# A new order for the steps of sixteen overlapped heads on four engines

## The chip, the cores and the metric

One Trainium2 chip, all 8 cores, each with its own 256 rows of the output and no exchange between cores. The time is device microseconds of the slowest core. The engines of a core: PE (TensorE; PEld are its weight loads), DVE (VectorE), ACT (ScalarE), POOL (GpSimd), SP (SyncE, which starts the DMAs). Everything is float32.

## What is computed

```python
xn = layernorm(x)                                    # x: 4 x 512 x 256
q, k = l2norm(xn @ Wq), l2norm(xn @ Wk); v = xn @ Wv  # 16 heads of 128
q, k, v = (silu(causal_conv4(z)) for z in (q, k, v))
beta = sigmoid(xn @ Wb)
g = -exp(A_log) * softplus(xn @ Wfa @ Wfb + dt_bias)
# per token t and head:
#   S = S * exp(g_t);  err = v_t - k_t S;  S += beta_t k_t err;  o_t = q_t S
gate = xn @ Wga @ Wgb
s = (rmsnorm(o) * rms_scale * sigmoid(gate)) @ Wo
m = silu(routed_experts(xn, top 2 of 8) + shared_expert(xn))
out = x + s * m
```

## The kernel before

A core handles one sequence of 512 tokens, 4 tiles of 128, of which the last 2 are its output. The recurrence is done in chunks of 128 tokens. For each head the work falls into steps, each a small function named as in the order tables:

- projections and their norms: `q_proj`, `q_sum`, `f_proj`, `v_proj.0/.1`, `k_proj.0/.1`, `k_sum`, `gate_proj` on PE, with squares, logs and exponents on ACT, and `q_norm`, `k_norm`, the convolutions `conv.z.i`, `series` and `f_gap` on DVE;
- the decays: POOL's `series`, `gap`, `sums` and `tree`;
- the pair products, by 7 levels: PE's `pairs.l` (L526) fills `pair_p`; DVE's `keep_keys.l` (L999) and `keep_queries.l` (L1005) take the products out, `decay_kb.l` (L1016) and `decay_kq.l` (L1026) multiply KB and KQ by the level's decays, and only then may `pairs.l+1` run;
- the inverse of a triangular matrix T, by levels 1 to 6 behind the pairs: PE's `x.l` (L539) needs the masked pairs of level l (`pair_masked`) and T as `update.l-1` left it; ACT copies X (L805); PE's `update.l` (L556) needs X and the flipped T; DVE's `update.l` (L1040) subtracts it from T, and `flip.l` (L1055) transposes T into U;
- the recurrence over the 4 tiles: PE's `err.j` (L590), a copy on ACT (L823), PE's `state.j` (L596), DVE's `state.j` (L1068, L1071), PE's `rest.j` (L578), DVE's `rest.j` (L1060), PE's `err.j+1`; then `out.j` (L609, L611), `out_sum`, `out_norm`, `gate`.

Heads overlap by a software pipeline that is written out by hand. Each engine has one table, in which an entry such as `x.4@2` stands for "level 4 of x, of the head 2 ahead of this slot's". The function `run` goes through the table once per slot, and leaves out entries whose head does not exist. So in one slot one head is projected, another is paired and inverted (`@2`), another runs its recurrence (`@1`), and a fourth is normalised (`@0`). A wait on a semaphore holds everything behind it on its engine. The last 5 chunks of the experts come after attention; the first 9 ride in the last slots as steps named `chunk_*`, three at a time, under the head numbers 16 to 18.

The first slot follows from the largest number ahead; two slots run, then the routing of the experts, then the rest:

```python
FIRST = -max(int(entry.split("@")[1]) for entry in (PE_ORDER + ACT_ORDER + DVE_ORDER + POOL_ORDER).split())
OPENING, HEADS = range(FIRST, FIRST + 2), range(FIRST + 2, H + TURNS_LEFT)
```

Of the kernel before, what the change touches and what calls it, by code (L numbers as in the profile page):

```python
# [50 lines left out]


PE_ORDER = """
    k_proj.0@3 chunk_weight.0@3 update.6@1 k_proj.1@3 chunk_weight.2@3 pairs.1@2 chunk_weight.1@3 k_sum@3
    err.0@1 x.1@2 pairs.2@2 update.1@2 out_sum@0 state.0@1 x.2@2 pairs.3@2 update.2@2 chunk_gate.2@4
    rest.1@1 gate_proj@3 x.3@2 pairs.4@2 update.3@2 q_sum@4 chunk_gate.0@4 err.1@1 x.4@2 pairs.5@2
    chunk_up.2@4 state.1@1 v_proj.0@4 update.4@2 v_proj.1@4 chunk_up.0@4 pairs.6@2 x.5@2 rest.2@1
    chunk_gate.1@4 f_proj@4 turn_kb@2 err.2@1 chunk_up.1@4 update.5@2 state.2@1 query_pairs@3 out.2@1
    rest.3@1 q_proj@5 turn_v@3 x.6@2 err.3@1 turn@2 pairs.0@3 out.3@1"""
# [4 lines left out]
DVE_ORDER = """
    conv.2.2@3 conv.0.3@3 conv.2.3@3 keep_keys.0@2 decay_kb.0@2 keep_queries.0@2 decay_kq.0@2 start_u@2
    flip.0@2 keep_keys.1@2 decay_kb.1@2 keep_queries.1@2 decay_kq.1@2 chunk_hidden.2@3 series@3 k_norm@3
    keep_keys.2@2 decay_kb.2@2 update.1@2 decay_kq.2@2 keep_queries.2@2 flip.1@2 state.0@1 conv.1.1@3
    keep_keys.3@2 decay_kb.3@2 chunk_hidden.0@3 update.2@2 keep_queries.3@2 decay_kq.3@2 flip.2@2 rest.1@1
    conv.1.2@3 keep_keys.4@2 decay_kb.4@2 update.3@2 keep_queries.4@2 decay_kq.4@2 conv.1.3@3 q_norm@4
    flip.3@2 keep_keys.5@2 decay_kb.5@2 f_gap@3 decay_kq.5@2 chunk_hidden.1@3 keep_queries.5@2 update.4@2  # L70
    flip.4@2 state.1@1 decay_kb.6@2 decay_kq.6@2 out_norm@0 rest.2@1 gate@0 keys_beta@3 start_kq@3 state.2@1
    query_diag@3 update.5@2 rest.3@1 chunk_prod.0@4 chunk_prod.2@4 conv.0.1@4 conv.2.1@4 chunk_prod.1@4
    conv.0.2@4"""
# [1197 lines left out]
```

## Time and profile before

| | |
|---|---|
| three runs | 603.7, 604.57 and 607.46 us, median 604.57 us |
| profiled execution, core 7 (the slowest) | span 605.4 us, first to last instruction, which is also its time |
| spans of the 8 cores | 593.3 to 605.4 us |
| PE busy | 565.2 us, 93% |
| PE weight loads busy | 462.1 us, 76% |
| DVE busy | 469.0 us, 77% |
| ACT busy | 335.8 us, 55% |
| POOL busy | 176.5 us, 29% |

Busy shares are means over the whole span; PE's are of overlapping matmuls whose ends are modelled, so that the distance from one step's start to the next says more of what a step takes than its busy time. Matmuls of float32 appear in two passes each: a step of 4 matmuls has 8 records.

### The profile page before, as it was taken

What the parts mean: (1) busy time and instruction counts of PE and PEld (TensorE: products, weight loads), DVE (VectorE), ACT (ScalarE), POOL (GpSimd) and SP (SyncE); (2) the same over time, 40 slices, a digit from 0 to 9 for tenths busy, and PEclk for the clock granted to TensorE, in tenths of its full rate; (3) what the DMA queues carried; (4) which work ended last, traced back from release to release, by engine and by line L of the source; (5) the groups of instructions that cost most, each with busy time, mean ns of one, the idle gap of its engine ahead of it and who ended that gap; (6) DMA issues with size and microseconds to landing.
All of it is one profiled execution on the core that took longest, in us unless ns stands there. A gap on an engine that the chain in (4) does not pass through costs nothing. (4 is left out here: it accounts for less than half of the span.)

```text
span 605.4 us, 11291 instructions; the slowest of 8 cores (593.3 to 605.4 us)
## 1 busy us (share of the span) xinstructions
PE 565.2 (93%) x3756; PEld 462.1 (76%) x3756; DVE 469.0 (77%) x1059; ACT 335.8 (55%) x706; POOL 176.5 (29%) x197
## 2 busy tenths in 40 slices
...
DMA packets 14088, 22.84 MB, mean 38 GB/s; under 512 B 3664, under 2 KB 9392, under 8 KB 14032
## 3 DMA queue, kind: packets, MB, share of 16 engines
...
q14 instruction: 24, 0.20, 0.1%
...
## 5 line engine op out<-in xcount | busy, mean ns | idle before, releaser
L526 PE MATMUL pair_p<-KQ,KB 128*128 128x128 f32 (+3 forms) x896 | 121.6, 279 | 2.9 <-DVE KQ L1026 2.1
L526 PEld LDWEIGHTS pair_p<-KQ,KB 128*128 128x128 f32 (+1 forms) x896 | 106.7, 186 | 22.6 <-issue 18.1
L539 PE MATMUL solve_p<-T,pairT 128*128 128x64 f32 x640 | 87.4, 281 | 1.2 <-DVE T L1040 0.9
L539 PEld LDWEIGHTS solve_p<-T,pairT 128*128 128x128 f32 x640 | 80.2, 196 | 10.4 <-issue 8.4
L556 PEld LDWEIGHTS solve_p<-X,U 128*128 128x128 f32 x640 | 80.8, 195 | 6.8 <-issue 6.7
L805 ACT ACTIVATE X<-solve_p 128x256 f32<-128x256 f32 x96 | 36.6, 381 | 86.8 <-PE solve_p L539 85.2
L556 PE MATMUL solve_p<-X,U 128*128 128x64 f32 x640 | 81.9, 272 | 0.0
L379 POOL TENSOR_TENSOR f_fix<-f_series,f_fix 128x512 f32<-128x512 f32 x16 | 24.1, 1506 | 177.3 <-DVE f_fix L963 177.3
L394 POOL TENSOR_TENSOR tree<-tree 128x384 f32<-128x384 f32 (+2 forms) x96 | 63.0, 657 | 37.5 <-ACT tree L756 31.2
L999 DVE TENSOR_TENSOR pairT<-pair_p,masks 128x256 f32<-128x256 f32 x96 | 40.6, 423 | 31.8 <-PE pair_p L526 29.3
L1026 DVE TENSOR_TENSOR KQ<-KQ,tree 128x384 f32<-128x384 f32 x112 | 64.4, 575 | 0.0
L1016 DVE TENSOR_TENSOR KB<-KB,tree 128x256 f32<-128x256 f32 x112 | 56.0, 500 | 5.1 <-PE pair_p L526 5.0
L1055 DVE STREAM_TRANSPOSE U<-T 128x512 f32<-128x512 f32 x64 | 45.1, 704 | 0.6
L482 PE MATMUL proj<-xnT,weights 128*128 128x512 f32 x64 | 35.0, 635 | 4.0 <-DVE pad_q L938 4.0
L951 DVE SCALAR_TENSOR_TENSOR acc_v<-pad_v,par,acc_v 128x512 f32<-128x512 f32 x48 | 35.9, 749 | 2.5 <-ACT acc_v L749 2.4
L362 POOL TENSOR_SCALAR f_series<-f_exp 128x512 f32<-128x512 f32 x16 | 17.1, 1068 | 70.8 <-ACT f_exp L729 70.7
L1040 DVE TENSOR_TENSOR T<-T,solve_p 128x256 f32<-128x256 f32 x80 | 33.3, 416 | 4.7 <-PE solve_p L556 1.5
L951 DVE SCALAR_TENSOR_TENSOR acc_k<-pad_k,par,acc_k 128x512 f32<-128x512 f32 x48 | 35.3, 736 | 1.0 <-ACT acc_k L749 0.8
L468 PE MATMUL proj<-xnT,weights 128*128 128x512 f32 x64 | 35.6, 645 | 0.0
L1005 DVE COPY_PREDICATED AqT<-masks_u,pair_p 128x128 f32<-128x128 uint32 x96 | 32.4, 338 | 0.0
L373 POOL TENSOR_TENSOR f_fix<-f_ln,f_series 128x512 f32<-128x512 f32 x16 | 20.4, 1276 | 36.5 <-DVE f_series L957 34.7
L578 PE MATMUL back_p<-state,KQ 128*128 128x128 f32 x96 | 21.8, 309 | 5.3 <-DVE state L1071 5.3
...
## 6 DMA issues: line engine op xcount, KB each, us to landing
...
```

Of the source, the lines that this page charges most:

```text
L394: pool.tensor_tensor(decays(n, l + 1).unsqueeze(2), of[:, :, 0:1], of[:, :, 1:2], ALU.mult).then_inc(s.tree_step, 1)
L468: last = pe.matmul(proj1[:, :], weight(n, HK + i), xnT[:, i, :], start=(i == 0), stop=(i == HK - 1))
L482: last = pe.matmul(proj0[:, :], weight(n, 2 * HK + i), xnT[:, i, :], start=(i == 0), stop=(i == HK - 1))
L526: last = pe.matmul(pair_p[rows, j, 0:64 * parts].rearrange("p (c s l) -> p c s l", c=parts, l=1 << l), KB[:, tokens(j)][:, rows], later, s ...
L539: last = pe.matmul(solve_p[:, j, 0:64].rearrange("p (s l) -> p s l", l=1 << l), pairT[:, n % 2, l, j, :], left(T[:, j:j + 1, :], l)[:, 0, ...
L556: last = pe.matmul(solve_p[:, j, 64:128].rearrange("p (s l) -> p s l", l=1 << l), U[:, n % 2, j, :], X[:, j, :].rearrange("p (s l) -> p s ...
L805: act.activation(X[rows, :, :], solve_p[rows, :, 0:64], ACT.Copy).then_inc(s.solve_drained, 1)
L951: dve.scalar_tensor_tensor(out=acc[:, :], in0=pad[:, i:i + cols], scalar=param(n, TAPS * z + i), in1=acc[:, :], op0=ALU.mult, op1=ALU.add) ...
L999: dve.tensor_tensor(right(pairT[:, n % 2, l, :, :], l), half(pair_p[:, :, :], 0, l), mask_of(masks, l, NT), ALU.mult).then_inc(s.pair_mask ...
L1016: dve.tensor_tensor(early, early, of[:, 0:S // (2 * L), 1:2].broadcast_to([P, S // (2 * L), L]), ALU.mult).then_inc(s.decay_step, 1)
L1026: dve.tensor_tensor(late, late, of[:, :, 0:1].broadcast_to([P, KQT * P // (2 * L), L]), ALU.mult).then_inc(s.decay_step, 1)
L1055: dve.transpose(other, mine).then_inc(s.flipped, 1)
```

## The change

The three tables of PE, ACT and DVE are replaced. POOL's and SP's instructions stay in the same order. Every step is still there once a head, with the same waits, the same buffers and the same shapes. What differs is the order inside a slot and for some steps the slot itself: `q_proj` goes from 5 heads ahead to 4; `k_proj`, `k_sum`, `k_square` and the convolutions `conv.0.3`, `conv.2.2` from 3 to 4; PE's `update.6` from 1 to 2; `keep_keys.0` and `keep_queries.0` from 2 to 3; `chunk_gate.2` and the `chunk_up` steps .1 and .2 from 4 to 3, `chunk_silu` and `chunk_prod` from 4 to 3, `chunk_hidden.2` from 3 to 2. The first slot is now -4 instead of -5, so the routing stands behind slot -3 instead of slot -4.

```diff
@@ -51,26 +51,26 @@
 PE_ORDER = """
-    k_proj.0@3 chunk_weight.0@3 update.6@1 k_proj.1@3 chunk_weight.2@3 pairs.1@2 chunk_weight.1@3 k_sum@3
...
+    err.0@1 chunk_gate.2@3 state.0@1 pairs.1@2 chunk_up.1@3 q_proj@4 chunk_up.2@3 x.1@2 rest.1@1
...
 ACT_ORDER = """
...
+    solved@1 err.0@1 f_exp@3 k_norm@3 f_log@3 tap.1@3 chunk_silu@3 x.1@2 err.1@1 out_copy@0 x.2@2
...
 DVE_ORDER = """
...
+    decay_kb.0@2 decay_kq.0@2 start_u@2 conv.2.3@3 chunk_hidden.2@2 state.0@1 flip.0@2 keep_keys.1@2
...
```

**Levels 3 to 5 on PE.** Before, in a slot in the middle: `x.3`, `pairs.4` (two rows), `update.3`, `q_sum`, `err.1`, `x.4`, `pairs.5`.

```order
L539 MATMUL solve_p<-T,pairT 128x64 x4
L526 MATMUL pair_p<-KQ,KB 128x64 x2
L526 MATMUL pair_p<-KQ,KB 128x128 x2
L556 MATMUL solve_p<-X,U 128x64 x4
L453 MATMUL ssq_p<-rnorm_q,ones 128x259
L590 MATMUL back_p<-rest,U 128x128
L539 MATMUL solve_p<-T,pairT 128x64 x4
L526 MATMUL pair_p<-KQ,KB 128x64 x2
L526 MATMUL pair_p<-KQ,KB 128x128 x2
```

After, the same stretch: `update.2`, `q_sum`, `x.3`, `pairs.4`, `rest.2`, `update.3`, `x.4`, `pairs.5`.

```order
L556 MATMUL solve_p<-X,U 128x64 x4
L453 MATMUL ssq_p<-rnorm_q,ones 128x259
L539 MATMUL solve_p<-T,pairT 128x64 x4
L526 MATMUL pair_p<-KQ,KB 128x64 x2
L526 MATMUL pair_p<-KQ,KB 128x128 x2
L578 MATMUL back_p<-state,KQ 128x128
L556 MATMUL solve_p<-X,U 128x64 x4
L539 MATMUL solve_p<-T,pairT 128x64 x4
L526 MATMUL pair_p<-KQ,KB 128x64 x2
L526 MATMUL pair_p<-KQ,KB 128x128 x2
```

Between `update.3` and `x.4` stood `q_sum` and an `err`, and now nothing; `q_sum` is ahead of `x.3`.

**Level 2 on PE.** Before: `pairs.2`, `update.1`, `out_sum`, `state.0`, `x.2`, `pairs.3`.

```order
L526 MATMUL pair_p<-KQ,KB 128x64 x2
L526 MATMUL pair_p<-KQ,KB 128x128 x2
L556 MATMUL solve_p<-X,U 128x64 x4
L621 MATMUL o_p<-o_sq,ones 128x256
L596 MATMUL back_p<-err,KB_tok 128x128
L539 MATMUL solve_p<-T,pairT 128x64 x4
L526 MATMUL pair_p<-KQ,KB 128x64 x2
L526 MATMUL pair_p<-KQ,KB 128x128 x2
```

After, from the start of a slot: `err.0`, `state.0`, `pairs.1`, `q_proj`, `x.1`, `rest.1`, `pairs.2`, `update.1`, `err.1`, `x.2`.

```order
L590 MATMUL back_p<-V_tok,U 128x128
L596 MATMUL back_p<-err,KB_tok 128x128
L526 MATMUL pair_p<-KQ,KB 128x64 x2
L526 MATMUL pair_p<-KQ,KB 128x128 x2
L443 MATMUL proj<-xnT,weights 128x259 x2
L539 MATMUL solve_p<-T,pairT 128x64 x4
L578 MATMUL back_p<-state,KQ 128x128
L526 MATMUL pair_p<-KQ,KB 128x64 x2
L526 MATMUL pair_p<-KQ,KB 128x128 x2
L556 MATMUL solve_p<-X,U 128x64 x4
L590 MATMUL back_p<-rest,U 128x128
L539 MATMUL solve_p<-T,pairT 128x64 x4
```

Between `update.1` and `x.2` `out_sum` and `state.0` gave place to `err.1` alone, and `state.0` is now right behind `err.0`, where before five rows stood between them.

**Levels 3 and 4 on DVE.** Before: `update.2`, `keep_queries.3`, `decay_kq.3`, `flip.2`, `rest.1`, a convolution of k, `keep_keys.4`, `decay_kb.4`, `update.3`, and so on.

```order
L1040 TENSOR_TENSOR T<-T,solve_p 128x64x4
L1005 COPY_PREDICATED AqT<-masks_u,pair_p 128x16x8
L1026 TENSOR_TENSOR KQ<-KQ,tree 128x48x8
L1055 STREAM_TRANSPOSE U<-T 128x512
L1060 TENSOR_TENSOR rest<-V_tok,back_p 128x128
L951 SCALAR_TENSOR_TENSOR acc_k<-pad_k,par,acc_k 128x512
L999 TENSOR_TENSOR pairT<-pair_p,masks 128x16x16
L1016 TENSOR_TENSOR KB<-KB,tree 128x16x16
L1040 TENSOR_TENSOR T<-T,solve_p 128x32x8
L1005 COPY_PREDICATED AqT<-masks_u,pair_p 128x8x16
```

After: `update.2`, `state.1`, `decay_kq.3`, `flip.2`, a convolution, `f_gap`, `decay_kb.4`, `keep_keys.4`, `rest.2`, `keep_queries.4`, `update.3`, `decay_kq.4`.

```order
L1040 TENSOR_TENSOR T<-T,solve_p 128x64x4
L1071 SCALAR_TENSOR_TENSOR state<-state,tile_decay,back_p 128x128
L1026 TENSOR_TENSOR KQ<-KQ,tree 128x48x8
L1055 STREAM_TRANSPOSE U<-T 128x512
L951 SCALAR_TENSOR_TENSOR acc_k<-pad_k,par,acc_k 128x512
L963 SCALAR_TENSOR_TENSOR f_fix<-f_exp,f_fix 128x512
L1016 TENSOR_TENSOR KB<-KB,tree 128x16x16
L999 TENSOR_TENSOR pairT<-pair_p,masks 128x16x16
L1060 TENSOR_TENSOR rest<-V_tok,back_p 128x128
L1005 COPY_PREDICATED AqT<-masks_u,pair_p 128x8x16
L1040 TENSOR_TENSOR T<-T,solve_p 128x32x8
L1026 TENSOR_TENSOR KQ<-KQ,tree 128x24x16
```

`f_gap` (L963) has moved here from level 5, and `keep_queries.4` now goes ahead of `update.3`.

## Rows read from the trace of the kernel before

**Rows 1.** The cores' spans and mean granted clock (two of eight).
```profile
core 1: 593.3 us, clock 0.979
...
core 7: 605.4 us, clock 0.959
```

**Rows 2.** Busy time by stretch: length, each engine's busy time (instructions), clock, DMA share, GB/s.
```profile
30.00:45.00 15.00, 8.88 (x13) 3.48 (x14) 7.76 (x20) 6.55 (x11) 3.24 (x4) 0.51 0.10 35
...
296.60:326.60 30.00, 29.59 (x218) 24.71 (x217) 27.50 (x62) 19.65 (x42) 10.62 (x13) 1.00 0.09 28
...
515.00:530.00 15.00, 15.00 (x81) 14.36 (x82) 7.43 (x19) 2.31 (x6) 0.00 (x0) 0.65 0.01 2
```

**Rows 3.** Start of U, once a head: duration min/median/max, first and last start.
```profile
L1035 DVE TENSOR_TENSOR U<-ident,pairT x16: 671/676/680, 56.8 to 506.4; 128x512 f32<-128x512 f32 x16
```

**Rows 4.** Timeline of PE, levels 3 and 4 of one head: start, time, line.
```profile
303.23 1.11 PE L526 MATMUL pair_p<-KQ,KB 128*128 128x64 f32 x8
304.18 1.00 PE L556 MATMUL solve_p<-X,U 128*128 128x64 f32 x8
305.02 0.44 PE L578 MATMUL back_p<-state,KQ 128*128 128x128 f32 x2
305.30 0.60 PE L489 MATMUL proj<-gaT,weights 128*128 128x256 f32 x2
305.79 1.08 PE L539 MATMUL solve_p<-T,pairT 128*128 128x64 f32 x8
306.70 1.11 PE L526 MATMUL pair_p<-KQ,KB 128*128 128x64 f32 x8
```

**Rows 5.** Timeline of DVE: k_norm, level 3 and what follows, f_gap.
```profile
300.28 0.69 DVE L944 TENSOR_TENSOR pad_k<-proj,rnorm_k 128x512 f32<-128x512 f32 x1 [0.21 <-ACT rnorm_k L707]
...
304.38 0.42 DVE L999 TENSOR_TENSOR pairT<-pair_p,masks 128x256 f32<-128x256 f32 x1
304.72 0.41 DVE L1016 TENSOR_TENSOR KB<-KB,tree 128x256 f32<-128x256 f32 x1
305.22 0.42 DVE L1040 TENSOR_TENSOR T<-T,solve_p 128x256 f32<-128x256 f32 x1
305.56 0.28 DVE L1005 COPY_PREDICATED AqT<-masks_u,pair_p 128x128 f32<-128x128 uint32 x1
305.76 0.55 DVE L1026 TENSOR_TENSOR KQ<-KQ,tree 128x384 f32<-128x384 f32 x1
306.23 0.70 DVE L1055 STREAM_TRANSPOSE U<-T 128x512 f32<-128x512 f32 x1
306.86 0.25 DVE L1060 TENSOR_TENSOR rest<-V_tok,back_p 128x128 f32<-128x128 f32 x1
307.03 0.73 DVE L951 SCALAR_TENSOR_TENSOR acc_k<-pad_k,par,acc_k 128x512 f32<-128x512 f32 x1
...
311.99 0.68 DVE L963 SCALAR_TENSOR_TENSOR f_fix<-f_exp,f_fix 128x512 f32<-128x512 f32 x1
```

**Rows 6.** Timeline of PE and ACT at the end of a slot: err and its copy.
```profile
320.07 0.49 PE L578 MATMUL back_p<-state,KQ 128*128 128x128 f32 x2 [0.41 <-DVE state L1071]
...
322.40 0.49 PE L590 MATMUL back_p<-rest,U 128*128 128x128 f32 x2
...
322.93 0.28 ACT L823 ACTIVATE err<-back_p 128x128 f32<-128x128 f32 x1 [0.37 <-PE back_p L590]
```

**Rows 7.** Timeline of the opening: the routing, and head 0's level 1.
```profile
31.76 0.59 PE L431 MATMUL o_p<-ident,routed 128*8 128x128 f32 x2 [5.47 <-DVE routed L930]
...
56.94 1.17 PE L526 MATMUL pair_p<-KQ,KB 128*128 128x64 f32 x8 [1.44 <-DVE KQ L1026]
```

**Rows 8.** Timeline of DVE and POOL where they meet: KQ at levels 0 and 5.
```profile
83.95 1.31 POOL L365 TENSOR_TENSOR f_series<-f_series,f_exp 128x512 f32<-128x512 f32 x1
...
84.30 1.38 DVE L1026 TENSOR_TENSOR KQ<-KQ,tree 128x384 f32<-128x384 f32 x1
...
312.59 0.55 DVE L1026 TENSOR_TENSOR KQ<-KQ,tree 128x384 f32<-128x384 f32 x1
```

More of the change, by code:

```diff
@@ L53 @@
 PE_ORDER = """
-    k_proj.0@3 chunk_weight.0@3 update.6@1 k_proj.1@3 chunk_weight.2@3 pairs.1@2 chunk_weight.1@3 k_sum@3
[L55 to L58, printed above, removed]
@@ L59 @@
-    rest.3@1 q_proj@5 turn_v@3 x.6@2 err.3@1 turn@2 pairs.0@3 out.3@1"""
+    err.0@1 chunk_gate.2@3 state.0@1 pairs.1@2 chunk_up.1@3 q_proj@4 chunk_up.2@3 x.1@2 rest.1@1
+    pairs.2@2 update.1@2 chunk_weight.0@3 err.1@1 x.2@2 gate_proj@3 pairs.3@2 state.1@1 update.2@2
+    q_sum@4 x.3@2 pairs.4@2 rest.2@1 chunk_gate.0@4 update.3@2 x.4@2 pairs.5@2 err.2@1 f_proj@4
+    v_proj.0@4 chunk_weight.1@3 update.4@2 state.2@1 out_sum@0 pairs.6@2 x.5@2 turn_kb@2 update.5@2
+    rest.3@1 v_proj.1@4 chunk_up.0@4 query_pairs@3 k_proj.0@4 turn@2 turn_v@3 x.6@2 k_proj.1@4
@@ L60 @@
+    chunk_weight.2@3 err.3@1 pairs.0@3 k_sum@4 update.6@2 out.2@1 chunk_gate.1@4 out.3@1"""
 ACT_ORDER = """
-    out_square@0 f_exp@3 k_square@3 f_log@3 solved@1 k_norm@3 x.1@2 out_copy@0 q_square@4 err.0@1 tap.1@3
-    x.2@2 out_norm@0 x.3@2 q_norm@4 err.1@1 x.4@2 silu@3 keep_top@2 x.5@2 query_top@2 decay@3 kb_tok@2
-    err.2@1 tap.0@4 v_copy@4 tap.2@4 f_relu@4 chunk_silu@4 f_abs@4 v_tok@3 err.3@1 turned@2 x.6@2"""
+    solved@1 err.0@1 f_exp@3 k_norm@3 f_log@3 tap.1@3 chunk_silu@3 x.1@2 err.1@1 out_copy@0 x.2@2
@@ L64 @@
+    q_square@4 q_norm@4 x.3@2 silu@3 x.4@2 err.2@1 out_square@0 f_abs@4 tap.0@4 keep_top@2 query_top@2
+    x.5@2 decay@3 kb_tok@2 f_relu@4 v_copy@4 out_norm@0 tap.2@4 turned@2 v_tok@3 x.6@2 k_square@4 err.3@1"""
 DVE_ORDER = """
-    conv.2.2@3 conv.0.3@3 conv.2.3@3 keep_keys.0@2 decay_kb.0@2 keep_queries.0@2 decay_kq.0@2 start_u@2
-    flip.0@2 keep_keys.1@2 decay_kb.1@2 keep_queries.1@2 decay_kq.1@2 chunk_hidden.2@3 series@3 k_norm@3
-    keep_keys.2@2 decay_kb.2@2 update.1@2 decay_kq.2@2 keep_queries.2@2 flip.1@2 state.0@1 conv.1.1@3
@@ L68 @@
[L68 to L72, printed above, removed]
@@ L73 @@
-    conv.0.2@4"""
+    decay_kb.0@2 decay_kq.0@2 start_u@2 conv.2.3@3 chunk_hidden.2@2 state.0@1 flip.0@2 keep_keys.1@2
+    k_norm@3 keep_queries.1@2 decay_kb.1@2 decay_kq.1@2 conv.1.1@3 chunk_prod.0@3 chunk_prod.1@3 rest.1@1
+    conv.1.2@3 keep_keys.2@2 decay_kb.2@2 keep_queries.2@2 update.1@2 decay_kq.2@2 chunk_hidden.0@3
+    flip.1@2 series@3 decay_kb.3@2 keep_keys.3@2 keep_queries.3@2 update.2@2 state.1@1 decay_kq.3@2
+    flip.2@2 conv.1.3@3 f_gap@3 decay_kb.4@2 keep_keys.4@2 rest.2@1 keep_queries.4@2 update.3@2
```

4 lines of the change are left out of this document (added).

## The prediction

> **What bounds the kernel now.** I read the cores first, then the busy time by stretch, then the timeline of one slot, engine by engine. The cores show that the slowest, core 7, had a mean clock of 0.959 over 605.4 us and core 1 of 0.979 over 593.3 us [rows 1]: 605.4 x 0.041 = 24.8 us against 593.3 x 0.021 = 12.5 us lost to a lower clock, and that difference, 12.3 us, is the whole difference of the spans (12.1 us). So apart from the clock all cores take the same. The low clock lies in the opening (0.51 from 30 to 45 us) and, on core 7, in the drain (0.65 from 515 to 530 us); in the middle it is 1.00 [rows 2].
>
> The middle is regular. The start of U stands once in every slot, 16 times from 56.8 to 506.4 us [rows 3], so a slot takes 449.6 / 15 = 29.97 us. In it PE is busy for 29.59 us of 30 and DVE for 27.50 us [rows 2]: both are nearly full, and a wait on PE lengthens the slot by all of itself. The timeline of one level says how long steps take on PE, from start to start: pairs 0.95 us, update 0.84, rest 0.28, gate_proj 0.49, x 0.91 [rows 4].
>
> The loop that matters runs between PE and DVE. DVE takes up a level's products 1.15 us after PE has begun on them (303.23 to 304.38), and PE's update 1.04 us after its start (304.18 to 305.22). In DVE, from start to start or by their own length: keep_keys 0.34, decay_kb 0.41, update 0.42, keep_queries 0.20, decay_kq 0.47, flip 0.63, rest 0.17, a convolution 0.73, f_gap 0.68, k_norm 0.69 [rows 4, 5]. DVE's update ended at 305.64 and x.3 began at 305.79, so about 0.1 us goes between an end and the next engine's start. Nothing waited there, because rest and gate_proj, 0.77 us together, stood on PE between update and x. That cover is what I follow through the new order.
>
> **What goes away.** The chain of the recurrence had one wait in each slot, behind the last state: PE stood for 0.41 us by the row, nearer 0.55 with the weight load [rows 6]. In the new order the steps of err, rest and state are further apart there, and update.5, v_proj.1, query_pairs and k_proj stand between rest.3 and err.3. I take 0.55 us off each slot.
>
> **What comes in, by places.** Each is the time to the moment at which the last producer is done, less the PE work that stands in between.
>
> 1. x.4, right behind update.3. With nothing in between, the least is 1.04 + 0.42 + 0.1 = 1.56 us from update.3 to x.4, where update.3 itself takes 0.84: a wait of 0.7 us whatever else happens. DVE makes it longer. From the end of its update.2 to the end of its update.3 it now runs state 0.3, decay_kq 0.47, flip 0.63, convolution 0.73, f_gap 0.68, decay_kb 0.41, keep_keys 0.34, rest 0.17, keep_queries 0.20 and update 0.42, together 4.35 us. PE in the same time needs 0.1 + x.3 0.91 + pairs.4 0.95 + rest.2 0.28 + update.3 0.84 = 3.1 us. The difference is 1.25, and as DVE's rows overlap by up to 0.08 each I take 1.2 us. Ends: 0.7 and 1.4.
>
> 2. x.2, behind update.1 and one err (0.26). The least wait is 1.56 - 0.84 - 0.26 = 0.45. DVE, between decay_kq.1 (which releases pairs.2) and the end of update.1, runs two convolutions 1.46, rest 0.17, keep_keys 0.34, decay_kb 0.41, keep_queries 0.20 and update 0.42, 3.0 us; PE has 0.95 + 0.84 + 0.26 = 2.05. I take 0.9 us. Ends: 0.45 and 1.0.
>
> 3. state.0, right behind err.0. PE's err to the start of ACT's copy took 0.53, the copy 0.28 [rows 6], and 0.1 behind it: 0.9 us, of which the err itself covers 0.33. I take 0.55 us. Ends: 0.4 and 0.7.
>
> 4. pairs.2. Its DVE work is now keep_keys, k_norm, keep_queries, decay_kb, decay_kq: 1.15 + 0.34 + 0.69 + 0.20 + 0.41 + 0.55 + 0.1 = 3.45 us behind pairs.1, while PE has pairs.1 0.95, q_proj 0.9 (twice the passes of gate_proj), x.1 0.91 and rest.1 0.28, 3.05 us. I take 0.4 us. Ends: 0 and 0.6, since k_norm waits itself for ACT, where it now follows two other steps.
>
> 5. x.3 and turn_kb. Behind update.2 stands q_sum alone (0.49), which leaves about 0.1 us of 1.56; turn_kb comes one x behind pairs.6, which is about 0.2 us less than DVE's decay_kb.6 needs. I take 0.3 us together. Ends: 0 and 0.6.
>
> What is hidden: state.1 to rest.3 and the ends of the inverse (x.6, update.6, solved). Between x.6 and update.6 stand k_proj.1, err.3, pairs.0 and k_sum, over 2.5 us, more than the copies on ACT; between update.6 and err.0 the two outs, 0.9 us, about as long as the copy of the solution. If that cover went it would cost a few tenths more. The step k_proj, moved a slot ahead, needs f_relu from ACT, which by the order there is just in time.
>
> A slot so takes 3.35 us more and 0.55 us less: 2.8 us longer, 32.8 us. Thirteen slots are of this kind (those in which three or four heads overlap, from slot -1 to slot 11): 13 x 2.8 = 36 us. Slot -2 has no recurrence to fill it but the same x.2 and x.4: 2 us. In slots 12 and 13 q_proj, q_sum and then k_proj are gone, and with them the cover of x.1 and x.3, while chunks give some back: 4 us together. Slots 14 and 15 are the recurrence and chunks as before: 0.
>
> **The opening.** Before, the routing stood ahead of head 0's k_proj and ended at 32.3 us, and pairs.1 of head 0 began at 56.94 [rows 7]. Now the k chain of head 0 comes before the routing, and the routing stands between pairs.0 and pairs.1. Its 5.5 us of waiting [rows 7] is not saved, only moved; what is saved is that two heads' chains of squares, logs and exponents overlap more. I can bound that only: nothing, or the 8 us of a chain that starts earlier. I take 4 us.
>
> **The sum.** 36 + 2 + 4 - 4 = 38 us. Against the profiled execution that is 605.4 + 38 = 643.4; the median of the runs, 604.57, is 0.8 us below that execution's span, so 643 us.
>
> **Rivals.**
>
> *Only the bare waits.* DVE catches up while PE stands, since it had 2.5 us free in a slot, and only the structural parts are paid: 0.7 + 0.45 + 0.4 - 0.55 = 1.0 us a slot, 15 us in 15 slots, less 4: 616 us. For it: three of my five waits are computed with DVE full. Against: in places 1 and 2 the DVE rows really stand in a line behind the same release. Between this and the forecast lie 625 to 630 us. Chance 0.17.
>
> *The opening gains more than the slots lose (faster).* Before, PE was busy for only 8.88 us of 15 from 30 to 45 us, at a clock of 0.51 [rows 2]. If the whole k chain of head 0 came 8 us earlier, and the waits inside a slot came to no more than the 0.55 us that goes, the time would be 604.6 - 8 = 597 us. It decides at a wait of x.4 and x.2 together below 0.4 us, and they come to at least 1.15 [rows 4, 5]. A page of the Trainium skill points to the same side: Perfetto Trace Analysis, "Identifying the Most-Contended Engine", says that the busy share of matmuls is no measure of headroom and that the share of weight loads is; by it PE has 5.3 us of 30 free (24.71 of 30 in weight loads [rows 2]), and waits could be paid out of that. The distances from start to start say otherwise, as the steps follow one another without such a gap [rows 4]. Chance 0.06.
>
> *DVE and POOL collide.* KQ at level 0 took 1.38 us while POOL's series ran, and KQ at level 5 took 0.55 [rows 8]. In the new ACT order f_exp comes later against DVE's level 1, and POOL's series falls on decay_kb.1 or decay_kq.1, on the way to pairs.2. At 1.38 - 0.55 = 0.8 us a slot that is 11 us more: 654 us. The Trainium skill, SBUF — State Buffer, "SBUF: two separate sides", has it that a DVE instruction with two SBUF inputs and a GpSimd one exclude each other for a whole instruction; the trace agrees at level 0. Chance 0.07.
>
> *The clock falls in the middle.* PE would stand for a tenth of each slot. The clock was low behind a stretch in which PE often waited, and 1.00 where it was busy 29.59 of 30 us [rows 2]. A fall like core 7's costs 15 x 0.35 = 5.3 us in the stretch from 515 to 530 us alone [rows 2]; three or more of them give 660 us and over. Chance 0.06.
>
> *No difference.* The order on each engine changes, but PE is bound by its content and the waits find other cover: within 1% (about what a measurement of this kernel can tell from no change). Chance 0.03.
>
> *The forecast*, 632 to 655 us, has 0.61.
>
> **Range and chances.** The ends of the five places give 1.55 to 4.3 us a slot, less 0.55: 1.0 to 3.75, so 13 to 49 us in the thirteen slots, and with the opening at 0 to -8 and the drain 616 to 658 us. The range is 615 to 658: it holds the forecast, the bare waits and the collision, 0.85, less some of their tails. Faster by over 1%: 0.06; within 1%: 0.03; slower by over 1%: 0.91.
>
> **What would show it.** The start of U should stand 32.8 us apart instead of 29.97 (32 to 33.6). PE's busy time should stay near 29 us a slot, and its idle time appear ahead of L539, released by T of DVE's L1040, twice in a slot, ahead of L596 released by ACT's err L823, and ahead of L526 released by DVE's KQ L1026. The wait of L578 for DVE's state should be gone. Head 0's second pairs should begin at about 53 us. I am wrong if U stands less than 30.5 us apart, or if DVE turns out idle while PE waits for it; then the waits were covered by something that the order doesn't show.

## The result: 657 us, slower by 8.6%

The changed kernel took 657.12 us (median of 4 runs, 656.95 to 658.32), the kernel before 604.13 us on the same chip (4 runs, 603.11 to 607.46). The ratio is 1.086, with a 95% interval of 1.0797 to 1.0923. The forecast was 643 us with a range of 615 to 658. The sign and the mechanism held. The size fell 14 us short: 657 us lies above the 632 to 655 us to which the forecast itself gave 0.61, and inside the range by 1 us. Now and then an execution of this program shows all cores of a die at a lower clock and takes some per cent longer; the ratios leave such executions out.

**The cores**, slowest and one of the faster ones, with the same columns as [rows 1]:

```profile
core 0: 642.4 us, clock 0.967
...
core 5: 655.2 us, clock 0.944
```

The span times the mean clock takes the low clock out of a core's time, roughly: it assumes that everything slows down with PE. The eight cores before give 579 to 581 us, the eight after 618 to 622 us. So about 40 us of the difference are there at full clock on every core. Core 5 adds another part: by the same product it lost 655.2 x 0.056 = 36.7 us to the low clock, where the slowest core before lost 24.8 us.

**The start of U**, once a head, against [rows 3]:

```profile
L1035 DVE TENSOR_TENSOR U<-ident,pairT x16: 679/682/685, 53.6 to 554.6; 128x512 f32<-128x512 f32 x16
```

That is 501.0 / 15 = 33.4 us a slot instead of 29.97. From one U to the next it is 32.7 us in most slots, 34.4 us in three of the middle on this core, and 41.2 us in the first (30.0 to 30.8 us on the six cores whose clock was low for a shorter time there).

**Busy time by stretch** on core 5, against [rows 2]: the opening, slot -2, one slot in the middle, and the stretch in which core 7 was slow before.

```profile
30.00:45.00 15.00, 10.08 (x25) 4.94 (x25) 8.00 (x15) 11.22 (x20) 8.32 (x11) 0.66 0.16 47
47.00:81.00 34.00, 26.91 (x113) 24.51 (x113) 21.94 (x68) 10.64 (x20) 5.99 (x5) 0.53 0.14 54
324.50:357.20 32.70, 30.45 (x220) 24.99 (x218) 26.63 (x62) 19.71 (x42) 9.76 (x12) 1.00 0.09 26
515.00:530.00 15.00, 13.70 (x95) 10.34 (x94) 12.25 (x27) 10.27 (x22) 5.64 (x9) 1.00 0.01 1
```

In the middle both PE and DVE now have time to spare at a full clock (2.2 and 6.1 us a slot, where it was 0.4 and 2.5 in 30 us). Neither engine is the bound any more; the loop between them is. Slot -2 ran at a clock of 0.53.

**The waits of PE** on core 5 from 150 to 470 us (what waited, for what: us in total, times, longest):

```profile
PE solve_p L539 <- DVE T L1040: 13.4, 19, 0.9
PE back_p L596 <- ACT err L823: 3.7, 10, 0.4
PE pair_p L526 <- DVE KQ L1026: 1.9, 10, 0.2
```

These are the three waits that the forecast named, and the one of L578 for DVE's state [rows 6] is gone. Now one slot in the order of time, on PE (start, time, line, idle time before it), from `err.0` to `pairs.5`:

```profile
325.51 0.39 PE L590 MATMUL back_p<-V_tok,U 128*128 128x128 f32 x2
326.26 0.49 PE L596 MATMUL back_p<-err,KB_tok 128*128 128x128 f32 x2 [0.37 <-ACT err L823]
...
329.20 0.44 PE L578 MATMUL back_p<-state,KQ 128*128 128x128 f32 x2
329.83 1.16 PE L526 MATMUL pair_p<-KQ,KB 128*128 128x64 f32 x8 [0.19 <-DVE KQ L1026]
...
331.67 0.44 PE L590 MATMUL back_p<-rest,U 128*128 128x128 f32 x2
332.64 1.08 PE L539 MATMUL solve_p<-T,pairT 128*128 128x64 f32 x8 [0.54 <-DVE T L1040]
...
338.86 1.00 PE L556 MATMUL solve_p<-X,U 128*128 128x64 f32 x8
340.76 1.08 PE L539 MATMUL solve_p<-T,pairT 128*128 128x64 f32 x8 [0.89 <-DVE T L1040]
341.67 1.11 PE L526 MATMUL pair_p<-KQ,KB 128*128 128x64 f32 x8
```

The brackets show a little less than what is lost, so something has to be added to each. `update.3` shows 1.00 us, but the next step used to follow 0.84 us behind its start [rows 4], so the true stop before `x.4` is 340.76 - 338.86 - 0.84 = 1.06 us, of which the row calls 0.89 idle. That is also why PE's busy time rose by nearly 1 us a slot though its work is the same: behind each wait, a tail that was overlapped now shows. In the same way `x.2` stands 332.64 - 331.67 - 0.26 = 0.71 us, `pairs.2` 0.35 us, `state.0` 0.5 us.

DVE on the way to `x.4`, with POOL's two rows that fall into it:

```profile
335.13 0.64 DVE L1016 TENSOR_TENSOR KB<-KB,tree 128x256 f32<-128x256 f32 x1 [0.98 <-PE pair_p L526]
...
336.23 0.41 DVE L1040 TENSOR_TENSOR T<-T,solve_p 128x256 f32<-128x256 f32 x1
...
338.54 0.68 DVE L963 SCALAR_TENSOR_TENSOR f_fix<-f_exp,f_fix 128x512 f32<-128x512 f32 x1
339.14 0.41 DVE L1016 TENSOR_TENSOR KB<-KB,tree 128x256 f32<-128x256 f32 x1
...
340.21 0.41 DVE L1040 TENSOR_TENSOR T<-T,solve_p 128x256 f32<-128x256 f32 x1
```

```profile
334.23 1.26 POOL L373 TENSOR_TENSOR f_fix<-f_ln,f_series 128x512 f32<-128x512 f32 x1 [5.44 <-DVE f_series L957]
...
339.30 1.39 POOL L379 TENSOR_TENSOR f_fix<-f_series,f_fix 128x512 f32<-128x512 f32 x1 [3.80 <-DVE f_fix L963]
```

DVE went from 336.23 to 340.21, 3.98 us between two updates, without a wait, while PE's `update.3` had begun at 338.86 and would have allowed DVE's at 339.90. Those 0.31 us are DVE's queue; the other 0.75 us of the stop are the bare distance from `update.3` to `x.4`, 1.6 us less 0.84.

**The opening**, against [rows 7]:

```profile
52.96 0.59 PE L431 MATMUL o_p<-ident,routed 128*8 128x128 f32 x2 [5.46 <-DVE routed L930]
53.78 1.11 PE L526 MATMUL pair_p<-KQ,KB 128*128 128x64 f32 x4 [0.23 <-DVE KQ L1026]
```

The routing waits for as long as before, and head 0's `pairs.1` begins 3.2 us earlier. (The view ends inside this step, so it shows 4 of its 8 matmuls.)

**The clock.** Means over 40 equal slices of the span, tenths:

```profile
PEclk9975599999999999999999999999999999998599
```

The single falls in the middle are too short for a slice. On core 5 they begin 17.6 to 17.8 us behind the start of a slot, three times; on core 1 twice and on the six others four times each, in the same place. On every core the next fall comes one slot or six slots behind the last. One shows in the rows behind `x.4`, in the slot from 192.1 us:

```profile
208.34 1.08 PE L539 MATMUL solve_p<-T,pairT 128*128 128x64 f32 x8 [0.89 <-DVE T L1040]
209.25 1.55 PE L526 MATMUL pair_p<-KQ,KB 128*128 128x64 f32 x8
210.60 0.63 PE L590 MATMUL back_p<-rest,U 128*128 128x128 f32 x2
211.02 1.91 PE L461 MATMUL proj<-faT,weights 128*128 128x512 f32 x2
```

The same `pairs.5` takes 1.11 us in the slot shown above. Each fall costs 1.7 us: 34.4 us instead of 32.7. Before, core 5's slots from 114 us on are 30.2 us long one after another, but for one of 29.8.

### The profile page after: what moved, and what is told of

Its sections match the earlier page's. It is cut to its first block and busy times, and to the rows that moved or that the text cites. A ratio compares the mean times of both kernels' runs of the same rounds, so it can differ in the third digit from the quotient of the medians.

```text
span 655.2 us, 11291 instructions; the slowest of 8 cores (641.5 to 655.2 us)
## 1 busy us (share of the span) xinstructions
PE 586.9 (90%) x3756; PEld 473.0 (72%) x3756; DVE 452.7 (69%) x1059; ACT 338.1 (52%) x706; POOL 162.3 (25%) x197
## 5 line engine op out<-in xcount | busy, mean ns | idle before, releaser
L526 PE MATMUL pair_p<-KQ,KB 128*128 128x128 f32 (+3 forms) x896 | 125.2, 284 | 3.1 <-DVE KQ L1026 3.0
L526 PEld LDWEIGHTS pair_p<-KQ,KB 128*128 128x128 f32 (+1 forms) x896 | 110.2, 191 | 13.3 <-DVE KQ L1026 6.7
L539 PE MATMUL solve_p<-T,pairT 128*128 128x64 f32 x640 | 88.7, 283 | 25.2 <-DVE T L1040 22.9
L539 PEld LDWEIGHTS solve_p<-T,pairT 128*128 128x128 f32 x640 | 82.0, 198 | 38.8 <-issue 22.4
L556 PE MATMUL solve_p<-X,U 128*128 128x64 f32 x640 | 84.6, 277 | 2.5 <-ACT X L805 0.2
L394 POOL TENSOR_TENSOR tree<-tree 128x384 f32<-128x384 f32 (+2 forms) x96 | 51.5, 536 | 128.4 <-ACT tree L756 122.1
L1016 DVE TENSOR_TENSOR KB<-KB,tree 128x256 f32<-128x256 f32 x112 | 51.8, 462 | 23.1 <-PE pair_p L526 23.0
L1026 DVE TENSOR_TENSOR KQ<-KQ,tree 128x384 f32<-128x384 f32 x112 | 62.2, 555 | 0.0
L805 ACT ACTIVATE X<-solve_p 128x256 f32<-128x256 f32 x96 | 36.8, 383 | 48.2 <-PE solve_p L539 47.4
L823 ACT ACTIVATE err<-back_p 128x128 f32<-128x128 f32 x64 | 17.7, 276 | 61.2 <-PE back_p L590 60.9
L362 POOL TENSOR_SCALAR f_series<-f_exp 128x512 f32<-128x512 f32 x16 | 10.3, 645 | 109.4 <-ACT f_exp L729 109.4
L379 POOL TENSOR_TENSOR f_fix<-f_series,f_fix 128x512 f32<-128x512 f32 x16 | 22.0, 1377 | 60.2 <-DVE f_fix L963 60.2
```

The source lines that it names most:

```text
L394: pool.tensor_tensor(decays(n, l + 1).unsqueeze(2), of[:, :, 0:1], of[:, :, 1:2], ALU.mult).then_inc(s.tree_step, 1)
L526: last = pe.matmul(pair_p[rows, j, 0:64 * parts].rearrange("p (c s l) -> p c s l", c=parts, l=1 << l), KB[:, tokens(j)][:, rows], later, s ...
L539: last = pe.matmul(solve_p[:, j, 0:64].rearrange("p (s l) -> p s l", l=1 << l), pairT[:, n % 2, l, j, :], left(T[:, j:j + 1, :], l)[:, 0, ...
L556: last = pe.matmul(solve_p[:, j, 64:128].rearrange("p (s l) -> p s l", l=1 << l), U[:, n % 2, j, :], X[:, j, :].rearrange("p (s l) -> p s ...
L805: act.activation(X[rows, :, :], solve_p[rows, :, 0:64], ACT.Copy).then_inc(s.solve_drained, 1)
L1016: dve.tensor_tensor(early, early, of[:, 0:S // (2 * L), 1:2].broadcast_to([P, S // (2 * L), L]), ALU.mult).then_inc(s.decay_step, 1)
```

## Experiments

In all of them "slot" is the distance from one U to the next in the middle where the clock was 1.00, unless a low clock is named. Each ratio is against the kernel before, on the same chip. The question after the result had two parts: is each wait worth what it shows, and where do the falls of the clock come from?

### f_gap back behind decay_kb.5

```diff
 DVE_ORDER
-    flip.2@2 conv.1.3@3 f_gap@3 decay_kb.4@2 ... decay_kb.5@2 keep_queries.5@2
+    flip.2@2 conv.1.3@3 decay_kb.4@2 ... decay_kb.5@2 f_gap@3 keep_queries.5@2
```

> The changed kernel with one step of DVE moved: f_gap goes from level 4 back to level 5. Theory A (each wait is the distance of one producer chain, and several chains run close behind one another): in the changed kernel DVE's update.3 started 0.31 us later than PE's update.3 allowed, so removing f_gap's 0.60 us from its way gives back only 0.31 us a slot; 32.69 becomes 32.4 us a slot, and 15 slots give 5 us: about 652 us. Rival B (DVE's queue is what x.4 waits for): the whole 0.60 us, 9 us: 648 us. Rival C (PE's content is the bound and the rest is the clock): no change, 657 us.

Measured: 649.38 us (648.45 to 649.86, 4 runs), ratio 1.0743 (1.0646 to 1.0839). The slot was 32.40 us, 0.29 shorter. With `f_gap` gone, the stop before `x.4` fell to what the bare distance demands:

```profile
259.85 1.07 PE L539 MATMUL solve_p<-T,pairT 128*128 128x64 f32 x8 [0.61 <-DVE T L1040]
```

0.29 us in 12 slots is 3.5 us, but the first and the last distance between two U grew by 0.7 and 1.2 us, so that 1.7 us are left. The time fell by 7.7 us, and most of that is the clock: the middle of all eight cores ran at 1.00 without a fall, and the three falls of core 5 had been 5.0 us. On average a core lost 14.9 us to the low clock, in the changed kernel 25.2 us. So with a stop shorter by 0.3 us the falls were gone as well, which no theory of this run had said. The edit also brought a collision: `decay_kq.5` now takes 1.65 us beside POOL's L379, and it cost the slot in the middle nothing. A collision counts only where it makes PE's next step wait longer.

### gate_proj between update.1 and x.2

```diff
 PE_ORDER
-    update.1@2 chunk_weight.0@3 err.1@1 x.2@2 gate_proj@3 pairs.3@2
+    update.1@2 chunk_weight.0@3 err.1@1 gate_proj@3 x.2@2 pairs.3@2
```

> The changed kernel with one step of PE moved: gate_proj goes from behind x.2 to ahead of it, where PE waited 0.7 us for DVE's update.1. Theory A: the 0.49 us of gate_proj falls into the wait, pairs.3 comes 0.49 us earlier, DVE was idle for 0.98 us there and can follow: 32.2 us a slot, 7 us less, about 650 us. Rival B (DVE's chain decides the slot wherever PE stands): 0 to 2 us less, since the wait shows up again at x.3 or x.4. Rival C (clock): 657 us.

Measured: 655.8 us (6 runs, 655.35 to 657.5 and one of 724.82 us with one die at a clock of 0.8), ratio 1.0859 (1.076 to 1.0958). The slot was 32.69 us, as in the changed kernel: missed. The wait at `x.2` went, and one at `x.3` took its place, since `decay_kb.3` ran into POOL:

```profile
322.54 1.27 POOL L373 TENSOR_TENSOR f_fix<-f_ln,f_series 128x512 f32<-128x512 f32 x1 [5.44 <-DVE f_series L957]
```

```profile
323.00 1.08 DVE L1016 TENSOR_TENSOR KB<-KB,tree 128x256 f32<-128x256 f32 x1 [0.54 <-PE pair_p L526]
```

```profile
325.09 1.08 PE L539 MATMUL solve_p<-T,pairT 128*128 128x64 f32 x8 [0.57 <-DVE T L1040]
```

The multiplication that takes 0.41 us by itself began while POOL was at work and ended at 324.08, 0.27 us behind POOL's row. In the changed kernel `decay_kb.3` met the same row later in its course, and took 0.64 us.

### state.0 behind pairs.1

```diff
 PE_ORDER
-    err.0@1 chunk_gate.2@3 state.0@1 pairs.1@2
+    err.0@1 chunk_gate.2@3 pairs.1@2 state.0@1
 ACT_ORDER
-    solved@1 err.0@1 f_exp@3 k_norm@3 f_log@3
+    solved@1 err.0@1 k_norm@3 f_exp@3 f_log@3
 DVE_ORDER
-    state.0@1 flip.0@2 keep_keys.1@2
+    flip.0@2 keep_keys.1@2 state.0@1
```

> The changed kernel with state.0 behind pairs.1 on PE, DVE's state.0 behind keep_keys.1, and ACT's k_norm ahead of f_exp (without that k_norm would hold pairs.2 where it is). Theory A: PE no longer waits for the copy of err.0, pairs.1 comes 0.75 us earlier and pairs.2 0.55 us: 32.1 us a slot, 8 us less, about 649 us. Rival B: DVE or ACT becomes late elsewhere, 0 to 3 us less. Rival C (clock): 657 us.

Measured: 711.3 us (704.72 to 714.09, 6 runs), ratio 1.1792 (1.1709 to 1.1875). The cover did take the wait of `state.0` away, and the slot still grew to 33.4 us. The later `f_exp` put POOL's series on `decay_kq.1`:

```profile
279.20 1.31 POOL L365 TENSOR_TENSOR f_series<-f_series,f_exp 128x512 f32<-128x512 f32 x1
279.32 1.61 DVE L1026 TENSOR_TENSOR KQ<-KQ,tree 128x384 f32<-128x384 f32 x1
...
280.99 1.16 PE L526 MATMUL pair_p<-KQ,KB 128*128 128x64 f32 x8 [1.53 <-DVE KQ L1026]
```

1.61 us instead of 0.54 us, and it stands on the way to `pairs.2`, which now waits 1.53 us. The time is worse than the slot says, and that is the clock, on core 5 from 200 to 480 us:

```profile
200.00:480.00 280.00, 256.97 (x1667) 215.06 (x1667) 214.43 (x469) 150.28 (x322) 74.55 (x89) 0.90 0.07 23
```

Span times clock is 615 to 622 us, no more than the changed kernel's, although the undisturbed slot is longer: where the clock is low only PE is slower, part of its waits vanish in its longer steps, and the product then takes off too much. It is a good measure only where little of a span is at the low clock. Most of the falls here begin 6.6 to 8.0 us into the slot, just behind the wait of `pairs.2`, and last for 7 to 24 us; three cores also have falls of 3.4 us at 19 to 21 us.

### The three together

The diffs of the three above, in one kernel.

> The three edits of the runs ahead together, in the changed kernel. Theory A: the waits add up, 0.31 + 0.49 + 0.55 = 1.35 us: 31.35 us a slot, 20 us less, about 637 us. If the falls of the clock in the middle (1.7 us each, 3 to 5 on a core of the changed kernel and none before) come from the waits, fewer of them are left, and it is up to 5 us less again: 632. Rival B (one chain through DVE decides, so that single gains do not add): 645 to 650 us.

Measured: 734.92 us (724.3 to 790.99, 5 runs), ratio 1.2093 (1.1962 to 1.2225). About half of the slots took 41.4 us, mostly at a low clock, and the shortest 34.0 us with one fall in each; none in the middle was free of it. An estimate for a slot at full clock is 34.0 - 1.7 = 32.3 us, less than the changed kernel's 32.69. So the slowest kernel of all isn't slow by its waits added up: `decay_kq.1` takes 1.62 us beside POOL as in the experiment ahead, and what it costs comes by way of the clock.

### The routing one slot earlier

```diff
-    OPENING, HEADS = range(FIRST, FIRST + 2), range(FIRST + 2, H + TURNS_LEFT)
+    OPENING, HEADS = range(FIRST, FIRST + 1), range(FIRST + 1, H + TURNS_LEFT)
```

> The changed kernel with one opening slot instead of two, so that the routing stands behind the first slot, where nearly the place of before is. The routing's wait on PE is not saved, 5.5 us either way. Theory A (the long low clock of the slowest cores in slot -2, which made that slot 41 us instead of 31, follows the waits of routing and opening at 36 to 53 us): with the routing early, the low clock lies in the opening, where PE waits anyway, and the slowest core gains 5 to 9 us: about 650 us. Rival (the clock falls somewhere in the opening whatever stands there, or PE's steps of two heads now overlap less): 655 to 660 us.

Measured: 657.53 us (654.73 to 658.91, 4 runs), ratio 1.0838 (1.0757 to 1.0919). No difference: slot -2 took 36.8 us instead of 41.2 us on core 5, but the low clock lay elsewhere in the opening, and a core lost 28.6 us to it on average. Where the routing stands made no difference that these runs can tell.

### The bare x.4 in the kernel before

```diff
 PE_ORDER (of before)
-    gate_proj@3 x.3@2 pairs.4@2 update.3@2 q_sum@4 chunk_gate.0@4 err.1@1 x.4@2
+    gate_proj@3 q_sum@4 x.3@2 pairs.4@2 chunk_gate.0@4 err.1@1 update.3@2 x.4@2
 DVE_ORDER (of before)
-    conv.1.2@3 keep_keys.4@2 ... decay_kb.5@2 f_gap@3 decay_kq.5@2
+    conv.1.2@3 f_gap@3 keep_keys.4@2 ... decay_kb.5@2 decay_kq.5@2
```

> The kernel before with one part of the change alone: q_sum goes ahead of x.3 and err.1 ahead of update.3, so that x.4 stands right behind update.3, and DVE's f_gap goes from level 5 to level 4. Theory A: x.4 can come 1.56 us behind update.3 at the earliest; with update.3 at 1.22 us behind a pairs.4 that is 0.49 us later than before, x.4 comes 0.7 us later than before: 30.7 us a slot, 15 slots: 11 us more, 615 us. Rival (the order changes but PE finds its time again, since nothing is added to its content): 604 us. If waits bring falls of the clock in the middle, each costs 1.7 us more.

Measured: 646.37 us (645.61 to 646.56, 4 runs), ratio 1.0654 (1.0593 to 1.0715). One of the five places, put into the kernel before, makes three quarters of the whole loss, but not by itself: a collision that the changed kernel doesn't have comes with it. The slots took 31.6 and 33.3 us in turn: 1.5 us more than the 30.16 of before, and 1.7 us for a fall of the clock in about every second one. The slot was to be 30.7 us; the rest is again POOL, this time its L379, which `f_gap` releases itself:

```profile
267.58 1.26 POOL L379 TENSOR_TENSOR f_fix<-f_series,f_fix 128x512 f32<-128x512 f32 x1 [7.02 <-DVE f_fix L963]
267.75 1.37 DVE L1016 TENSOR_TENSOR KB<-KB,tree 128x256 f32<-128x256 f32 x1
...
269.60 1.08 PE L539 MATMUL solve_p<-T,pairT 128*128 128x64 f32 x8 [1.29 <-DVE T L1040]
```

In the changed kernel `decay_kb.4` stands right behind `f_gap`, starts before POOL has taken the work up (339.14 against 339.30) and takes 0.41 us. Here `keep_keys.4` stands between them, POOL is first by 0.17 us, and it takes 1.37 us.

### q_proj ahead of rest.3 in the kernel before

```diff
 PE_ORDER (of before)
-    rest.3@1 q_proj@5 turn_v@3 x.6@2 err.3@1
+    q_proj@5 rest.3@1 turn_v@3 x.6@2 err.3@1
```

> The kernel before with q_proj ahead of rest.3 on PE, to cover the one wait of its slot (0.41 us by the row, about 0.55 with the weight load, for DVE's state behind the last state). Theory A: 0.45 to 0.55 us less a slot, 29.5 us, 7 us less: 597 us. Rival (DVE, busy 27.5 of 30 us, and its rest.3 coming 0.3 us later become the bound): 0 to 3 us less, 602 to 604 us.

Measured: 602.12 us (601.02 to 604.24, 10 runs) against 608.34 us (13 runs) on the same chip; ratio 0.9917 (0.9884 to 0.995). That is a small gain, under 1%, but clear of no change. Of the orders tried here only this one, and the last experiment that contains it, come out below the kernel before. The wait of [rows 6] is gone, as `q_proj` stands in it:

```profile
316.84 1.04 PE L443 MATMUL proj<-xnT,weights 128*128 128x259 f32 x4
317.71 0.38 PE L578 MATMUL back_p<-state,KQ 128*128 128x128 f32 x2
```

From the first U to the last it is 442.6 us instead of 449.6: 7.0 us less, 0.64 us in a slot in the middle and 0.47 us in the mean of 15. So the changed order's one gain was real, and could be had by moving one entry.

### state.0 behind pairs.1, with f_exp later still

```diff
 ACT_ORDER, PE and DVE as in "state.0 behind pairs.1"
-    err.0@1 k_norm@3 f_exp@3 f_log@3 tap.1@3 chunk_silu@3 x.1@2 err.1@1
+    err.0@1 k_norm@3 tap.1@3 f_exp@3 chunk_silu@3 x.1@2 f_log@3 err.1@1
```

> The changed kernel with state.0 behind pairs.1, as in e3_state, but with ACT's f_exp behind tap.1, so that POOL's series starts only after DVE's decay_kq.1. Theory D (e3 was slow because POOL's second instruction of series and DVE's decay_kq.1 held each other, 1.61 us instead of 0.54, and that wait on PE brought long stretches at the low clock): decay_kq.1 takes 0.54 us again, pairs.2 comes 0.5 us earlier than in the changed kernel, 32.1 us a slot, no falls of the clock behind pairs.2, those behind x.4 stay: about 649 us. Rival E (moving state.0 itself is what hurt): again near 711 us.

Measured: 699.12 us (698.72 to 699.63, 4 runs), ratio 1.1564 (1.149 to 1.1639); the undisturbed slot was 33.0 us. Missed by far: POOL's series left `decay_kq.1` (0.54 us again) and met `decay_kb.2` instead.

```profile
233.01 1.58 POOL L365 TENSOR_TENSOR f_series<-f_series,f_exp 128x512 f32<-128x512 f32 x1
```

```profile
233.72 1.15 DVE L1016 TENSOR_TENSOR KB<-KB,tree 128x256 f32<-128x256 f32 x1
```

```profile
235.54 1.08 PE L539 MATMUL solve_p<-T,pairT 128*128 128x64 f32 x8 [1.43 <-DVE T L1040]
```

The falls moved with the wait: most now begin 8.4 to 10.5 us into the slot, behind `x.2`.

### Four edits, with what the first runs had taught

The changed kernel with `f_gap` at level 5, `gate_proj` ahead of `x.2`, the last experiment's order around `state.0`, and `series` ahead of `flip.1` on DVE.

> The changed kernel with f_gap at level 5, gate_proj ahead of x.2, state.0 behind pairs.1 with f_exp late, and DVE's series ahead of flip.1, so that POOL's gap runs beside flip.1 and not beside decay_kb.3. Theory D: now the single gains add up, 0.3 + 0.5 + 0.5 us: 31.4 us a slot and no fall of the clock in the middle, 19 us from the slots and 7 us from the clock: about 631 us. Rival: a new meeting of POOL and DVE (f_gap at level 5 made decay_kq.5 1.64 us in e1_f_gap) brings a wait on PE over 1 us and with it low clock: 650 us or more.

Measured: 642.27 us (641.79 to 642.73, 4 runs), ratio 1.0624 (1.0568 to 1.0681); the slot was 32.31 us, not 31.4. The best of the versions of the changed order, and far from what its edits promise. `decay_kb.2` still takes 1.16 us beside POOL's L365, and `x.2` still waits:

```profile
283.27 1.16 DVE L1016 TENSOR_TENSOR KB<-KB,tree 128x256 f32<-128x256 f32 x1
```

```profile
285.11 1.08 PE L539 MATMUL solve_p<-T,pairT 128*128 128x64 f32 x8 [1.01 <-DVE T L1040]
```

No fall of the clock lay between 85 and 524 us on any core, although that stop is as long as the changed kernel's at `x.4` (1.1 us beyond the 0.49 us of `gate_proj`). So the length of one stop doesn't decide by itself.

### The stop filled with unread matmuls

```diff
@@ behind update.3 on PE @@
+                if l == 3:
+                    for _ in range(4):
+                        pe.matmul(turn_p[:, 0, :], ones[:, :], ident[:, :], start=True, stop=True)
```

> The changed kernel, with 4 matmuls of 128 x 128 put between update.3 and x.4, where PE waits 1.05 us; their result is read by nobody. All producers keep their times. Theory F (the clock falls behind that wait because PE stands): the slots keep their 32.7 us, the falls at 17.7 us into a slot are gone (3 to 5 on a core, 1.7 us each), the fastest cores come to 636 us from 642, the slowest to about 650 us, as its opening stays. Rival (the falls have another cause): 657 us, with falls as before. If the added work is in the way, slots grow by up to 0.2 us.

Measured: 647.09 us (640.3 to 648.04, 4 runs), ratio 1.0655 (1.0531 to 1.078). The matmuls are written where nothing reads them and lie in the stop between `update.3` and `x.4`; `x.4` begins as long behind `update.3` as it did (1.90 us):

```profile
258.77 1.00 PE L556 MATMUL solve_p<-X,U 128*128 128x64 f32 x8
259.61 1.11 PE L565 MATMUL turn_p<-ident,ones 128*128 128x128 f32 x8
260.67 1.08 PE L539 MATMUL solve_p<-T,pairT 128*128 128x64 f32 x8
```

```profile
200.00:480.00 280.00, 268.34 (x1927) 220.99 (x1926) 228.60 (x522) 168.61 (x360) 83.88 (x105) 1.00 0.07 25
```

The clock is 1.00 from 200 to 480 us, where the changed kernel has 0.98, and on all eight cores the slots in the middle are 32.7 us one and all. From the first U to the last it is 485.6 us, 36.0 more than before: this is what the new order costs there with no fall. The work and the other waits are the same, so it is the standing still at this place that brings the falls. The medians differ by 10 us, with a wide interval. A core with four falls was 7 us faster here (642.4 and 635.2 us on core 0), as 4 x 1.7 us says; of the slowest core's difference only 5 us are falls, and most of the rest is a shorter low clock in slot -2 (38.1 us instead of 41.2).

### series ahead of flip.1, with gate_proj ahead of x.2

```diff
 PE_ORDER as in "gate_proj between update.1 and x.2"; DVE_ORDER
-    flip.1@2 series@3 decay_kb.3@2
+    series@3 flip.1@2 decay_kb.3@2
```

> e2_gate_proj with one more edit: DVE's series ahead of flip.1, so that POOL's gap (1.26 us) has run by the time of decay_kb.3. Theory D (the 0.49 us of e2 was lost because decay_kb.3 was held by POOL's gap until it ended, 1.08 us instead of 0.41): decay_kb.3 takes 0.41 us, the slot is 32.2 us instead of 32.7, 7 us less than e2: about 649 us. Rival (DVE's chain decides in another way): 656 us as e2.

Measured: 651.8 us (648.19 to 654.64, 4 runs), ratio 1.0779 (1.0703 to 1.0856). The slot was 32.23 us, as expected: POOL starts 0.6 us earlier against `decay_kb.3` and is nearly done when that begins. The time came out 3 us above the 649 us expected.

```profile
264.39 1.27 POOL L373 TENSOR_TENSOR f_fix<-f_ln,f_series 128x512 f32<-128x512 f32 x1 [4.85 <-DVE f_series L957]
265.45 0.49 DVE L1016 TENSOR_TENSOR KB<-KB,tree 128x256 f32<-128x256 f32 x1 [0.51 <-PE pair_p L526]
```

Here the 0.46 us of the wait at `x.2` came off the slot. It is the same edit as the second experiment's; what failed there was not the arithmetic of the wait but the collision behind it.

### Unread matmuls in the opening and at the end, with q_proj ahead of rest.3

```diff
+                for _ in range(22):   # ahead of PE's wait for routed
+                    pe.matmul(turn_p[:, 0, :], ones[:, :], ident[:, :], start=True, stop=True)
...
+            for _ in range(8):        # behind the last out_sum
+                pe.matmul(turn_p[:, 0, :], ones[:, :], ident[:, :], start=True, stop=True)
```

> The kernel before with q_proj ahead of rest.3 (as e7_rest3), and matmuls that nobody reads where PE has nothing to do: 22 in the 5.5 us in which it waits for the routing, 8 behind the last out_sum, where it waits for the end of attention. Theory F (low clock follows stretches in which PE stands): less low clock in the opening and behind 560 us, where the steps of the experts ran at half speed; 4 to 8 us less than e7's 602: 594 to 598 us. Rival: the clock falls there whatever PE does, or the added matmuls run at the low clock and delay the next step: 600 to 606 us.

Measured: 598.62 us (598.35 to 602.54, 4 runs) against 603.88 us (601.38 to 614.64, 7 runs) on the same chip. That is a ratio of 0.991, where `q_proj` ahead of `rest.3` alone has 0.992, so no gain over it can be told. The clock did rise: over all executions a core lost 14.9 us to the low clock, where `q_proj` alone lost 22.2 us. But span times clock rose by 4 to 5 us. The unread matmuls kept the clock up and, by these numbers, took most of it back by their own time.

## Why the prediction was right, and where it fell short

**What bounds the kernel: right.** A stop of PE in the middle lengthens the slot by all of itself. The five stops measured (3.1 us) less the one removed (0.55 by the forecast, 0.64 when it was removed alone) give 2.5 us, and the slot went from 30.16 to 32.69 us.

**The five waits: right in kind, each somewhat smaller.** `x.4` 1.06 us (forecast 1.2), `x.2` 0.71 (0.9), `state.0` 0.5 (0.55), `pairs.2` 0.35 (0.4), and the last place 0.5 (0.3), of which `x.3` is 0.3 and `turn_kb` about 0.2. Their sum is 3.1 us against 3.35. Moving `f_gap` showed which part of the first is DVE's queue: 0.29 us of 1.06. Covering `x.2` gave 0.46 us once the collision behind it was out of the way. The stops at `state.0`, at `pairs.2` and in the last place are read from the rows; no run took one of them away cleanly. DVE needed 3.98 us between its updates where I had counted 4.35 less the overlaps; its rows overlap by more than I took off.

**What goes away: right.** The wait of `rest.3` came off; `q_proj` ahead of `rest.3` has it at 0.47 us in the mean and 0.64 us in a slot in the middle (forecast 0.55).

**The slot: right, with two small errors that cancel.** Forecast 32.8 us, measured 32.69; but the undisturbed slot of before is 30.16 us, where I had used the mean of 29.97 that the two short first slots pull down, and the waits were 0.25 us too high. So part of this hit is luck. PE's busy time didn't stay near 29 us a slot either, but rose to 30.45, by the tails that show behind the waits.

**The sum, term by term.** Between the two profiled cores the time grew by 655.2 - 605.4 = 49.8 us, where the forecast has 38: the first U came 3.2 us earlier, from the first U to the last it took 51.4 us longer, and behind the last U 1.6 us longer. Without the clock the terms come to 33.6 + 2.0 + 0.4 + 8.4 - 3.2 = 41.2 us:

- thirteen slots: 33.6 us (forecast 36);
- slot -2: 2.0 us at most (forecast 2), since even the 30.8 us of core 0 has some low clock in it;
- slot 12 and all that follows: 0.4 us in slot 12 and 8.4 us behind the last U (forecast 4);
- the opening: 3.2 us less (forecast 4).

The third of these was the term of the order that was sized wrong. The sum had put slots 14 and 15 at nothing, and behind the last U every core takes 91 to 93 us at full clock, where it was 82 to 84. On core 7 before and core 5 now:

```profile
506.40:605.40 99.00, 91.37 (x445) 76.34 (x442) 29.74 (x78) 21.89 (x49) 0.00 (x0) 0.84 0.09 28
554.60:655.20 100.60, 90.91 (x463) 73.60 (x461) 31.10 (x81) 26.02 (x54) 0.00 (x0) 0.91 0.09 27
```

The difference of clock, 0.84 and 0.91, hides it on these two. On cores without a low clock up to there (core 1 before, core 0 now) the last `out_sum` (L621) stands 43.2 and 50.0 us behind the last U, so most of it lies in the last slots of attention and not in the experts' chunks. Which waits make it wasn't looked into.

**What failed is the term for the clock.** The sum took the low clock as it was before, and the falling clock in the middle was a rival at 0.06. Between the two profiled cores it cost 5.0 + 10.4 - 6.8 = 8.6 us more than before. The 5.0 us are three falls of 1.7 us in the middle, where I had priced falls of 5 us each. The 10.4 us are slot -2 at a clock of 0.53 (core 0 had 0.85 there, and the slot took 30.8 us instead of 41.2). The 6.8 us are what the low clock behind the last U cost less than on core 7 before. With them the 49.8 us are complete. The row was in my hands: the clock was low behind stretches with waits. I read it for the opening and the drain, and didn't ask what a stop of 1.2 us in each of 13 slots would do. The upper end of the range, 658 us, was added up without any such loss, so that 657 us still lies inside it is luck in part.

**The other rivals.** Only the bare waits: the stop at `x.4` is 0.75 us of bare distance and 0.31 of queue, so this was three quarters of the truth for that place, but wrong as a whole at 616 us. The opening's gain: 3.2 us, nowhere near enough. The busy share of weight loads, 72% now and 76% before, pointed to room for the waits; there was none, as each wait lengthened the slot in full. DVE and POOL colliding, whose 654 us is the nearest of the rivals to the measured time, is not what happened in the changed kernel: `decay_kb.3` took 0.64 us instead of 0.41 and no other of these rows was longer. But it decided several of the experiments: 1.61, 1.15, 1.08 and 1.37 us for rows of 0.54 and 0.41.

**Open.** What makes a fall begin in some slots and not in others, at the same stop, isn't settled: the changed kernel stands 1.06 us in each slot and has 2 to 4 falls in 13, "four edits" stands as long elsewhere and has none. That the falls stand one or six slots apart on every core says that something regular decides, and no run here shows what. Nor is it known why some cores have a low clock in slot -2 and others don't.
